# A decoder layer's weight sums and one chunk's norm and transposes are put at other places in the order of work

**Trace summary.** One profiled execution on the slowest core, in us unless ns is written; L12 is line 12 of the kernel. 1 busy time (PEld: TensorE's weight loads), 2 busy tenths in 40 slices (PEclk: granted clock), 3 DMA queues, 4 the chain that ended last, 5 costly groups with the idle time before them and its releaser, 6 DMA issues.

```text
span 376.2 us, 5024 instructions
## 1 busy us (share of the span) xinstructions
PE 358.5 (95%) x1772; PEld 298.7 (79%) x1772; DVE 278.7 (74%) x554; ACT 234.7 (62%) x417; POOL 64.9 (17%) x101
## 2 busy tenths in 40 slices
PE   8999988499999999999999999999999999999993
PEld 4888876387878788888888997778888888888892
DVE  4339889968999579667695549977949958667775
ACT  2052564567777985768878227647778677786821
POOL 1113564611222001001001011000001001000023
PEclk9999999989999999999999999999999999999997
DMA  7999978880218766676854311304774955970002
GB/s 235 403 256 245 308 204 317 258 355 1 88 53 255 228 190 203 191 207 172 260 169 112 113 58 63 126 3 123 213 220 134 287 150 153 269 218 2 0 30 90
DMA packets 27839, 65.47 MB, mean 174 GB/s; under 512 B 2145, under 2 KB 2850, under 8 KB 27426
## 3 DMA queue, kind: packets, MB, share of 16 engines
q0 software_dynamic: 17568, 36.70, 36.1%
q1 hardware_dynamic: 9170, 26.81, 20.1%
q10 hardware_dynamic: 1072, 1.59, 1.2%
HBM read 52.51 MB, written 8.39 MB: 162 GB/s over the span
## 4 chain that ended last, share of the span: by engine, by line
PE 81%; DVE 12%; DMA 2%; ACT 2%; issue 1%; SPq 0%; POOLq 0%; DVEq 0%; POOL 0%; ACTq 0%
PE ps L1402 54%; PE ps L1359 11%; PE ps L1421 7%; DVE stats L846 3%; DMA wout<-in_wout 2%; PE ps L1326 2%; PE ps L1268 1%; PE ps L1281 1%; DVE prep L935 1%; DVE R L1027 1%; DVE res L912 1%; PE ps L1231 1%; PE ps L1227 1%; DVE mv L851 1%; DVE RT L988 1%
## 5 line engine op out<-in xcount | busy, mean ns | idle before, releaser
L1402 PE MATMUL ps<-Z_hi,a_blk 128*128 128x512 f32 x448 | 174.6, 390 | 0.2 <-issue 0.2
L1402 PE MATMUL ps<-Z_lo,a_blk 128*128 128x512 f32 x448 | 174.3, 389 | 0.0
L980 DVE TENSOR_TENSOR Z_lo<-R,Z_hi 128x512 fp32r<-128x512 f32 x128 | 80.6, 686 | 47.9 <-ACT Z_hi L637 47.9
L1402 PEld LDWEIGHTS ps<-Z_hi,a_blk 128*128 128x128 f32 x448 | 84.1, 188 | 18.7 <-issue 1.3
L1402 PEld LDWEIGHTS ps<-Z_lo,a_blk 128*128 128x128 f32 x448 | 84.1, 188 | 17.4
L637 ACT CAST Z_hi<-R 128x512 fp32r<-128x512 f32 x128 | 70.3, 620 | 7.5 <-DVE R L1027 7.4
L694 ACT ACTIVATE R<-ps,scales 128x512 f32<-128x512 f32 x48 | 31.6, 687 | 18.2 <-PE ps L1402 18.1
L1027 DVE SCALAR_TENSOR_TENSOR R<-ps,scales,R 128x512 f32<-128x512 f32 x32 | 23.8, 746 | 12.7 <-ACT R L661 12.7
L504 POOL DMA_DIRECT2D a_blk<-weight_sums x16 | 12.0, 751 | 111.9 <-PE ps L1402 111.8
L661 ACT ACTIVATE R<-ps,scales 128x512 f32<-128x512 f32 x32 | 21.7, 687 | 14.9 <-PE ps L1359 14.6
L1421 PE MATMUL ps<-W_out,Z_lo 128*128 128x256 f32 x128 | 30.8, 283 | 0.0
(11 more groups left out here) (115 smaller groups left out, 477.8 us busy)
## 6 DMA issues: line engine op xcount, KB each, us to landing
a_blk<-weight_sums POOLq DMA_DIRECT2D x16, 1024.0 KB, 5.3
a_blk<-in_ffn_w POOLq DMA_DIRECT2D x12, 1024.0 KB, 5.3
w_orig<-in_ffn_w SPq DMA_DIRECT2D x32, 352.0 KB, 3.3
prep<-in_ffn_w POOLq DMA_DIRECT2D x4, 1024.0 KB, 17.7
weight_sums<-prep SPq DMA_DIRECT2D x2, 2048.0 KB, 10.6
W<-in_ffn_w POOLq DMA_DIRECT2D x1, 2048.0 KB, 13.5
x2T_kept_rows<-x2T_all SPq DMA_DIRECT2D x4, 512.0 KB, 5.1
xT<-in_x_feat SPq DMA_DIRECT2D x3, 512.0 KB, 10.2
```

What stands on the lines that cost most here:

```text
L980: nc.vector.tensor_tensor(Z[z][1][:, k, :], raw[:, k, :], Z[z][0][:, k, :].bitcast(F32), ALU.subtract).then_inc(z_ready[z], 1)
L1402: mm = nc.tensor.matmul(ps[:, banks[m], :], a[:, k, m * P:(m + 1) * P], z[part][:, k, :], start=(FRESH[p] and k == 0 and part == 0), stop= ...
```

**Timings so far.**

| what | value |
| --- | --- |
| median of 3 runs | 377.91 us (377.72 to 377.93) |
| profiled execution, its own time | 377.9 us |
| its span, granted clock over it | 376.2 us, 0.99 |
| busy: PE, DVE, ACT, POOL | 95%, 74%, 62%, 17% |
| PE between 42 and 104 us: busy | 53.4 of 62 us |
| the chain that ended last, by engine | PE 81%, DVE 12%, DMA 2%, ACT 2%, issue 1% |
| load of a weight half for the sums (`prep`), x4, to landing | 17.7 us median |
| store of a layer's sums, x2, to landing | 10.6 us median |
| load of one block (`a_blk`), to landing | 5.3 us |

**Computes.**

```python
x = layernorm(x + linear_attention(x))            # causal, elu(.)+1 features, 64 wide
x = layernorm(x + xattn(x, ctx))                  # a query i < 1601 sees key i alone, the others the mean
h = silu((x @ w1.T) * s1) * ((x @ w2.T) * s2)     # 256 -> 1024
h = gelu((h @ h1.T) * hs1)                        # 1024 x 1024, "layer 0"
h = gelu((h @ h2.T) * hs2)                        # 1024 x 1024, "layer 1"
x = layernorm(x + (h @ w3.T) * ws3)               # 1024 -> 256; x is 2048 x 256, all float32
```

**Patch.** The first layer's weights are loaded and summed in two halves (half the k tiles each): the first in chunk 0 ahead of the residual, the second at the end of chunk 0; chunk 2 has none left. The second layer's are loaded once the first two chunks' transposed rows are stored and both operand splits are made, into a tile `prep1` that now lies in the memory of the looks' and the transposed rows' tiles; they are summed at the start of layer 0, and the looks begin once these sums are stored. The first moments of chunk 2 go to the last chunk, its first norm to the gates, its second moments and norm from the gates to layer 0 (chunk 3's follow later there), and its transposes, copies and split to the outputs. Two loads on the sync queue change places behind a wait.

```diff
@@ -66,7 +66,7 @@
 LOOK_COLS = WCOLS // LOOKS
-LOOKS_IN_STEP = [2, 1, 1, 2, 1, 1, 0]
+LOOKS_IN_STEP = [[0, 0, 1, 1, 1, 1, 1], [2, 1, 1, 2, 1, 1, 2], [2, 1, 1, 2, 1, 1, 1], [2, 1, 1, 2, 1, 1, 0]]
 assert LOOK_COLS * LOOKS == WCOLS
@@ -142,11 +142,13 @@
             w_int = [area(looking)(f"w_int{i}", [P, LOOK_COLS], I8) for i in range(2)]
+        with ExitStack() as second_sums:
+            prep1 = area(second_sums)("prep1", [P, 2, 2, HALF // 2, 2, T], F16)
         x2T_all = sb("x2T_all", [P, CHUNKS, DK, T])
         with ExitStack() as first_sums:
-            prep = [area(first_sums)("prep0", [P, 2, HALF, 2, T], F16)]
+            prep = [area(first_sums)("prep0", [P, 2, 2, HALF // 2, 2, T], F16), prep1]
         a_blk = [sb(f"a_blk{i}", [P, HALF, T], F32R) for i in range(A_SLOTS)]
-        res2 = sb("res2", [P, TT, D])
+        sb("to_R11", [P, TT, D])
@@ -353,13 +354,14 @@
             def keep_sums(layer):
-                sp.wait_ge(prep_step, 4 * (layer + 1))
-                sp.dma_start(sums_d[layer].rearrange("p h k o t -> p (h k o t)"),
-                             prep[layer][:, :, :, :, :].rearrange("p h k o t -> p (h k o t)")).then_inc(prep_stored[layer], 16)
+                sp.wait_ge(prep_step, 8 * (layer + 1))
+                sp.dma_start(sums_d[layer].rearrange("p a h k o t -> p (a h k o t)"),
+                             prep[layer][:, :, :, :, :, :].rearrange("p a h k o t -> p (a h k o t)")).then_inc(prep_stored[layer], 16)
             load_xT(1)
+            sp.wait_ge(wvo_done, 1)
+            load_xT(2)
             load_ctx(1)
-            load_xT(2)
             load_xt(1)
@@ -387,19 +389,17 @@
             keep_x2T(0)
+            keep_x2T(1)
             keep_sums(1)
-            keep_x2T(1)
-            keep_x2T(2)
-            for n in range(2):
-                sp.wait_ge(x2T_kept[n], 16)
-            sp.wait_ge(xs_ready, 2)
+            sp.wait_ge(prep_stored[1], 16)
             looks = itertools.count()
                 if layer == 2:
+                    keep_x2T(2)
                     store(0)
                 for p in range(STEPS):
-                    for _ in range(LOOKS_IN_STEP[p]):
+                    for _ in range(LOOKS_IN_STEP[layer][p]):
                         load_look(next(looks))
@@ -466,6 +466,8 @@
             def second_factors(n, done):
+                if n:
+                    pool.wait_ge(x2_made, n)
                 factors(mv_made[1], norm_ready[1], 1, n, done)
@@ -477,15 +479,15 @@
                 pool.wait_ge(u_copied, n + 1)
-                if n:
-                    pool.wait_ge(x2_made, n)
-                nc.gpsimd.tensor_tensor(res2[:, :, :], res1[n % 2][:, :, :], ub[n % 2][:, :, :], ALU.add).then_inc(res2_made, 1)
+                to = x2_all[:, n, :].rearrange("p (t d) -> p t d", d=D)
+                nc.gpsimd.tensor_tensor(to, res1[n % 2][:, :, :], ub[n % 2][:, :, :], ALU.add).then_inc(res2_made, 1)
...
                 for half in range(2):
-                    c = HIDDEN[layer] + HALF * half * F
-                    nc.gpsimd.dma_start(prep[layer][:, half, :, :, :].rearrange("p k o t -> p (k o t)"),
-                                        ffn_w[:, c:c + HALF * F], max_dma_last_dim=4096).then_inc(got_prep[layer], 16)
+                    for i_half in range(2):
+                        c = HIDDEN[layer] + (HALF * i_half + HALF // 2 * half) * F
+                        nc.gpsimd.dma_start(prep[layer][:, half, i_half, :, :, :].rearrange("p k o t -> p (k o t)"),
+                                            ffn_w[:, c:c + HALF // 2 * F], max_dma_last_dim=4096).then_inc(got_prep[layer][half], 16)
@@ -500,13 +502,14 @@
                     i_half, o_half = SUMS[p]
-                    block = sums_d[layer % 2, :, i_half, :, o_half, :]
-                nc.gpsimd.dma_start(a_blk[g % A_SLOTS][:, :, :], block).then_inc(got_block[g % A_SLOTS], 16)
+                    block = sums_d[layer % 2, :, :, i_half, :, o_half, :]
+                to = a_blk[g % A_SLOTS][:, :, :]
+                if p not in PLAIN:
+                    to = to.rearrange("p (a k) t -> p a k t", a=2)
+                nc.gpsimd.dma_start(to, block).then_inc(got_block[g % A_SLOTS], 16)
...
             load_prep(0)
-            pool.wait_ge(kv_done, 2)
-            load_prep(1)
             first_factors(0, 0)
@@ -520,12 +523,18 @@
             second_residual(2)
+            first_factors(3, 10)
+            for n in range(2):
+                pool.wait_ge(x2T_kept[n], 16)
+            pool.wait_ge(xs_ready, 2)
+            load_prep(1)
             nc.gpsimd.dma_start(W_out[:, :], ffn_w[:, W3:WCOLS]).then_inc(got_W_out, 16)
-            first_factors(3, 10)
+            second_residual(3)
+            load_block(A_SLOTS)
             second_factors(2, 12)
-            second_residual(3)
+            load_block(A_SLOTS + 1)
             second_factors(3, 14)
-            for g in range(A_SLOTS, LAYERS * STEPS):
+            for g in range(A_SLOTS + 2, LAYERS * STEPS):
                 load_block(g)
@@ -608,7 +617,7 @@
                     second_norm(n - 2)
-                if n >= 1:
+                if n >= 1 and not last:
                     first_norm(n - 1)
@@ -655,8 +664,6 @@
                         wait_z_ready(act, s - 1, out_op)
-                    if s == 0 and i == 3 * HALF:
-                        act.wait_ge(prep_stored[1], 16)
                     act.wait_ge(gate_done, GATE_SLOTS * s + i + 1)
@@ -669,15 +676,13 @@
                     if s == 0:
-                        if i == 8:
-                            second_norm(CHUNKS - 2)
+                        if i == 4:
+                            first_norm(CHUNKS - 2)
                         if i == 2:
...
                             first_norm(CHUNKS - 1)
-                        if i == 12:
-                            keep_x2T(2)
                     elif i == 3:
@@ -728,13 +733,11 @@
                     nc.scalar.copy(U2[:, m, :], ps[:, X[m], :]).then_inc(u2_made, 1)
-                if layer == 1:
-                    split_x_hi(2)
...
                 if layer == 0:
-                    second_norm(CHUNKS - 1)
+                    second_norm(CHUNKS - 2)
                 round_looks(2)
@@ -755,6 +758,8 @@
                     gelu_hi(layer, C11, s, C11_OUT if l else STEPS + B11, R11, k)
+                if layer == 0:
+                    second_norm(CHUNKS - 1)
                 round_looks(4)
@@ -784,6 +789,10 @@
                 hidden(2 * s + 1)
+                if s == 0:
+                    act.wait_ge(prep_stored[1], 16)
+                    keep_x2T(2)
+                    split_x_hi(2)
@@ -898,7 +907,9 @@
                 dve.wait_ge(res2_made, n + 1)
-                moments(1, n, res2)
+                if n:
+                    dve.wait_ge(norm_ready[1], n)
+                moments(1, n, x2_all[:, n, :].rearrange("p (t d) -> p t d", d=D))
@@ -919,26 +930,23 @@
-            def weight_sums(layer, second):
-
-                b = prep[layer]
+            def weight_sums(layer, half):
+
+                b, done = prep[layer][:, half], 8 * layer + 4 * half
                 a11, a21, a12, a22 = b[:, 0, :, 0, :], b[:, 0, :, 1, :], b[:, 1, :, 0, :], b[:, 1, :, 1, :]
-
-                if not second:
-                    dve.wait_ge(got_prep[layer], 32)
-                    nc.vector.tensor_tensor(a22, a21, a22, ALU.add).then_inc(prep_step, 1)
-                    nc.vector.tensor_tensor(a21, a11, a21, ALU.subtract).then_inc(prep_step, 1)
-                else:
-                    dve.wait_ge(prep_step, 4 * layer + 1)
-                    nc.vector.tensor_tensor(a11, a22, a11, ALU.subtract).then_inc(prep_step, 1)
-                    dve.wait_ge(prep_step, 4 * layer + 3)
-                    nc.vector.tensor_tensor(a12, a12, a11, ALU.subtract).then_inc(prep_step, 1)
+                dve.wait_ge(got_prep[layer][half], 32)
+                nc.vector.tensor_tensor(a22, a21, a22, ALU.add).then_inc(prep_step, 1)
+                nc.vector.tensor_tensor(a21, a11, a21, ALU.subtract).then_inc(prep_step, 1)
+                dve.wait_ge(prep_step, done + 1)
+                nc.vector.tensor_tensor(a11, a22, a11, ALU.subtract).then_inc(prep_step, 1)
+                dve.wait_ge(prep_step, done + 3)
+                nc.vector.tensor_tensor(a12, a12, a11, ALU.subtract).then_inc(prep_step, 1)
...
                 elu(n + 1)
-                if n == 2:
-                    weight_sums(0, second=True)
+                if n == 0:
+                    weight_sums(0, 0)
                 first_residual(n, 0)
@@ -948,17 +956,17 @@
                 cross_biased(n)
-                first_moments(n)
+                if n + 1 < CHUNKS - 1:
+                    first_moments(n)
                 if n == 0:
-                    weight_sums(0, second=False)
+                    weight_sums(0, 1)
...
                 split_x_lo(0)
-                weight_sums(1, second=False)
                 first_residual(n, 0)
```

(36 more changed lines are left out.)

**Predicted.** Up to the first 1024x1024 layer the vector engine's queue was taken to bind; 3.6 + 2.8 + 1.5 + 1.7 = 9.6 us at most, 2.1 us left as waits: 377.9 - 7.5 = 370.4 us, range 367.4 to 373.8.

**Outcome.** Run time went down by 0.61%.

The changed kernel takes 375.52 us (median of 4 runs, 374.81 to 376.40), the kernel before on the same chip 377.92 us (377.72 to 377.95): a ratio of 0.9939 with a 95% interval of 0.9915 to 0.9963. It is faster by 2.4 us, a small gain but clear of the noise; 7.5 us were forecast. The profiled execution took 376.40 us, with a span of 374.7 us and a granted clock of 0.988; it is the slowest of the four, so its trace shows 1.5 us of gain in the span and not 2.4.

What follows compares the result with a forecast made beforehand.

Steps and rivals of the forecast that it cites:

- Up to 9.6 us can be had, 7.5 of them come: Ahead of the 1024x1024 layers: at most 9.6 us of TensorE waits and slow clock removable, 7.5 us of gain forecast.
- TensorE's waits of 3.6, 2.8 and 1.5 us: Ahead of the layers: 3.6 us for the last residual, earlier 2.8 us (twice) and 1.5 us, all counted as removable.
- 1.7 us of slow clock: After the 3.6 us of idleness: granted clock 0.66 over 5 us, said to cost another 1.7 us, counted as removable.
- the wait of 1.5 us: Ahead of the layers: TensorE's wait for the copy of the cross attention, 1.5 us, counted whole as removable.
- the 2.1 us taken off: Left as waits: chunk 2's moments, the first gates' table load and second chunk's copies, up to 1 us in chunk 0.
- The transposes only change place: The second chunk's transposes, 0.9 us of TensorE, were to move without changing the time.
- The first half of the sums may delay chunk 0 by up to 1 us: First layer's first half of sums, in chunk 0's 3.0 us hole: inputs possibly late, up to 1 us within the 2.1.
- The wait of 2.8 us: Ahead of the layers: TensorE waits, 2.8 us (twice), partly behind the first layer's second pair of sums; counted as removable.
- It has several steps of 7.3 us in hand: In the layer: second layer's sums cost the vector engine about 5 us, but slack keeps this from TensorE; no cost.
- its strongest way to the other side: In the layer: load 17.7, sums 5, store 10.6 us in a row; looks wait, TensorE stops over 8 us; about 380 us.

**Why the prediction was right about the attention part and wrong about the time.**

**The main cause.** In the profiled execution the change starts the first 1024x1024 layer 8.1 us earlier, loses 5.8 us in that layer and the next, and pays 0.9 us behind them for transposes that stood ahead of them: 1.4 us are left. That execution is the slowest of four; in the median 2.4 us of 377.9 are left. The loss comes from one piece of side work: a check of the weights (a "look") that the change left in ScalarE's queue at step 2 of the first layer's seven steps (0 to 6). Its data can be loaded only when the second layer's sums, now made in that layer, have been stored, since they share memory. The load is issued at 114.1 us and lands at about 118.1 us; ScalarE stops for it and makes the gelus that step 3 needs too late. TensorE waits 3.3 us, from 117.8 to 121.0 us, and has a granted clock of 0.50 from 120 to 125 us and of 0.81 from 125 to 130 us. With that one look moved a step later, and nothing else, the kernel took 369.8 us instead of 375.5.

**"Up to 9.6 us can be had, 7.5 of them come": the total was right, one of its parts was not.** The prediction added up TensorE's waits of 3.6, 2.8 and 1.5 us ahead of the layers and 1.7 us of slow clock, and left 2.1 us of them as waits. The second layer's sums stood in VectorE's queue (6.8 us) between the things TensorE waited for. Leaving them out of the kernel before, and nothing else, made it 4.9 us faster, moved the layer's start from 103.9 to 99.1 us and the clock between 75 and 80 us from 0.66 to 1.00. With everything that the change does the layer started at 95.8 us: waits fell by 5.6 us and the 1.7 us of slow clock went, 7.3 us together. With the look out of the way the time is 369.8 us, where 370.4 us were forecast. But the wait of 1.5 us, for the copy of the cross attention, was counted among what can be had and stayed whole. In the kernel before it ended at 61.2 us, ahead of the second layer's sums (63.9 us), and with the first layer's sums gone from chunk 2 it is as long. That the 2.1 us taken off, for which other reasons were given, were enough to cover it was luck. About 2 us of the earlier start have no experiment of their own.

**"The transposes only change place": right.** They take 0.87 us between the outputs, as they did ahead of the layers.

**"The first half of the sums may delay chunk 0 by up to 1 us": it did not.** VectorE started on it at 23.8 us, without a wait for its data, and TensorE began on the next chunk as before (31.05 us, 31.08 us before the change).

**The wait of 2.8 us was counted whole, partly on account of the first layer's sums in chunk 2**; 1.6 us of it stood in that chunk. Putting half of the first layer's sums back there, in the kernel with the look moved, brought a wait of 1.3 us back and cost only 0.6 us, as a wait of 0.9 us behind it went away. Waits of TensorE that follow each other must not be added up as if each were to be had.

**"It has several steps of 7.3 us in hand", said of the vector engine in the layer, "so nothing there reaches TensorE": this is the step that failed.** The prediction put the second layer's sums, made inside the layer, at no cost. The slack was counted for VectorE's operands alone: those were indeed in time, the last low part for step 3 being made at 110.15 us for a start at 117.8 us. It was not counted for ScalarE, where in the kernel before the gelus for step 3 were already 0.20 us late. A stop of 3 us there could only go through. The way it happened was in the prediction, as its strongest way to the other side: load, sums and store in a row, looks waiting for the store in ScalarE's queue. It was taken to cost over 8 us or nothing, with no term in the sum; it measured 5.8 us. The pieces could be read beforehand in the trace of the kernel before. The layer starts at about 96 us, VectorE is done with its first operands 5 us later, and then come sums of 5 us, a store of 10.6 us (it took 8.1) and a look's load of 3.3 us (it took 4). As an estimate this ends at 120 us, and step 3 begins 22.0 us after the layer, at 118 us.

**The price of the wait.** In the profiled execution of the changed kernel it cost nearly double its length: the layers took 108.06 us with it and 101.77 us with the look moved, 3.27 us for the wait and 3.02 us behind it. TensorE's timeline in the changed kernel shows the second part: matmuls start 0.23 us apart ahead of the wait and 0.43 us apart behind it.

```profile
117.17 0.39 PE L1408 MATMUL ps<-Z_hi,a_blk 128*128 128x512 f32 x1
117.39 0.39 PE L1408 MATMUL ps<-Z_lo,a_blk 128*128 128x512 f32 x1
121.05 0.77 PE L1408 MATMUL ps<-Z_hi,a_blk 128*128 128x512 f32 x1 [3.27 <-issue]
121.61 0.63 PE L1408 MATMUL ps<-Z_lo,a_blk 128*128 128x512 f32 x1
122.04 0.63 PE L1408 MATMUL ps<-Z_hi,a_blk 128*128 128x512 f32 x1
```

The granted clock from 120 to 125 us is 0.50, the lower of its two levels, 1.2 instead of 2.4 GHz. The Trainium skill, "TensorE: Matmul & The Clock Gate", Part 1 (What's actually happening), names the same two levels, half rate after idleness; the trace agrees, with 0.43 us a matmul against 0.23.

The slow stretch behind a wait is not always that long. In the kernel with only chunk 2's norm moved behind the gelus TensorE waited 3.39 us at the same place, but the slow matmuls ended at about 124.1 us and not at 126.7 us, so they cost 1.73 us and not 3.02.

The runs also spread more: 374.8 to 376.4 us with the look at step 2, 369.8 to 370.0 us with it moved. The two traces with the look at step 2, those of the changed kernel and of the one with the norm moved, differ by 1.17 us in the layers (108.06 and 106.89 us) and by 1.22 us in time (376.40 and 375.18 us). The look's data was there at the same moment in both (118.17 and 118.13 us), so the length of the slow stretch explains this difference and the load's landing does not. The other executions have no trace.

**What to carry to other kernels.**

When side work moves into a stage where the bottleneck engine is busy throughout, ask of every engine's queue, and not only of the one that does the work, what will stop it there: a small operation that waits for a transfer stops everything behind it in its queue. Put such an operation behind the next deadline of its queue. Read the slack of a queue from the trace before (how long before its consumer's start did this engine finish, here -0.2 us), and price a stop of 3 us on TensorE at the wait plus the slow clock behind it, which was 3.0 us in one trace here and 1.7 us in another.

**What the runs showed of the hardware that was not expected.**

The change of activation table cost 1.28 us and nothing more at this place: with the look moved, the norm's last operation ended at 115.0 us, the table load ran from 115.01 to 116.29 us, and the gelus began at 116.30 us. The Trainium skill, "ScalarE: Activation LUTs", section "What ACT_TABLE_LOAD costs", gives about 1283 ns for the load and adds a drain of about 1380 ns. The trace agrees on the load; the drain does not show here, and the measurement decides.

The same float16 sums cost VectorE 6.8 us in the last chunk of the kernel before, where one of the four operations took 3.36 us instead of 1.2, and 5.15 us as eight halves at the head of the layer (100.82 to 105.97 us), where each took 0.7 us. GpSimd began an add on the residual 0.08 us ahead of the slow one:

```profile
69.52 2.36 POOL L482 TENSOR_TENSOR res<-res,ub 128x1024 f32<-128x1024 f32 x1 [0.61 <-ACT res L571]
69.60 3.36 DVE L935 TENSOR_TENSOR prep<-prep 128x2048 f16<-128x2048 f16 x1
```

VectorE's operation ended at 72.96 us, 1.08 us after the add (71.88 us), which is about the length of an undisturbed one. So it looks as if it was held until the add was done. During the eight halves GpSimd only issued one DMA. That the two are cause and effect was not tried.
